# Edge batches of a graph layer: POOL held at every second batch, residual rows and comparisons moved, index tables loaded in two parts

### What does this kernel compute?

```python
xn  = layernorm(x)
msg = relu(xn[src] + edge_attr)                  # 106250 x 256
agg = zeros_like(xn).at[dst].add(msg)            # sums by destination
...
q, k, v = split(xn @ W_qkv + b_qkv, 3)           # q and k centred
kv  = k2.T @ v                                   # k2: normalized squares of k
t2  = (q2 @ kv) / sqrt(N)
mix = (v + t2) @ W_out + b_out
...
```

### What does the change do?

The index tables are loaded in three parts instead of two: 96 rows, 7 rows and the last row (before: 103 rows and the last). POOL gathers only batch 0 inside the first stage; batch 1 is gathered at the start of the edge stage. Ahead of every even batch POOL also waits until the first add of the batch before has been done, which needs that batch's rows to have landed. On DVE the comparisons of a batch are made one by one ahead of the single adds of the batch before it, and these adds wait for the sums on PE of the batch before. The residual rows come behind the adds and the additions into the node sums. Several waits that other waits imply are left out.

```diff
--- before.py
+++ after.py
@@ -252,10 +252,11 @@
 
             for n in range(2):
                 load(n)
-            body = (NB - 1) * EB
+            body, even = (NB - 1) * EB, NB // 16 * 16
             t = lambda name: A[name]
             for to, name in ((dsti, "dst"), (srci, "src")):
-                sp.dma_start(to[0:NB - 1, :], t(name)[0:body].rearrange("(b i) -> b i", i=EB)).then_inc(tab_in, 16)
+                sp.dma_start(to[0:even, :], t(name)[0:even * EB].rearrange("(b i) -> b i", i=EB)).then_inc(tab_in, 16)
+                sp.dma_start(to[even:NB - 1, :], t(name)[even * EB:body].rearrange("(b i) -> b i", i=EB)).then_inc(tab_in, 16)
                 sp.dma_start(to[NB - 1:NB, :], t(name)[LAST:E].rearrange("(b i) -> b i", i=EB)).then_inc(tab_in, 16)
             load(2)
             sp.dma_start(wqkv[:, :, :], t("L0_mix_W_qkv").rearrange("(b p) n -> p b n", p=128)).then_inc(w_in, 16)
@@ -331,8 +332,7 @@
                 store(n)
             pool.wait_ge(src_ready, 2)
             pool.wait_ge(xn_st, 16 * (NG + 1))
-            for b in range(2):
-                gather(k, pool, b, b)
+            gather(k, pool, 0, 0)
 
         @block.vector
         def _(dve):
@@ -360,7 +360,7 @@
                 last.then_inc(xn_dve, 1)
 
             def table_floats():
-                dve.wait_ge(tab_in, 16 * 4)
+                dve.wait_ge(tab_in, 16 * 6)
                 dve.tensor_copy(dstf[:, :], dsti[:, :]).then_inc(tab_f, 1)
                 dve.tensor_copy(srcf[:, :], srci[:, :]).then_inc(tab_f, 1)
 
@@ -533,8 +533,8 @@
     ea_in = [sem(f"edge_attr_in{h}") for h in three]
     xt_in = [sem(f"rows_in_{h}") for h in two]
     r_out = [sem(f"residual_out{h}") for h in two]
-    added, relu_done, sel_done, win_full, evac = (sem(n) for n in (
-        "edges_added", "relu_done", "select_done", "window_full", "window_added"))
+    added, relu_done, win_full, evac = (sem(n) for n in (
+        "edges_added", "relu_done", "window_full", "window_added"))
     kp_full, kb_done, k2_done, rs_done, k4_done, kv_used = (sem(n) for n in (
         "key_psum_full", "key_done", "key_squared_done", "row_scaled_done", "key_fourth_done", "key_rows_used"))
     kx_copied, kx_turned, kxt_copied, norm_std, kw_full, kw_ready = (sem(n) for n in (
@@ -543,6 +543,8 @@
         "query_value_full", "query_squared_done", "query_fourth_done", "query_norm_done", "queryT_full", "queryT_done",
         "mix_full", "residual_done"))
     stray_full, stray_out = sem("strays_summed"), sem("strays_copied")
+    add_begun = sem("first_edges_added")
+    RUN = 2
     P1, P2 = 1, PT + 5
     FIN = PT + 3
 
@@ -601,26 +603,30 @@
 
         @block.gpsimd
         def _(pool):
-            for b in range(2, NB):
-                pool.wait_ge(added, b - 1)
+            for b in range(1, NB):
+                if b >= 2:
+                    pool.wait_ge(added, b - 1)
+                if b % RUN == 0:
+                    pool.wait_ge(add_begun, b)
                 gather(k, pool, b, b % 2)
 
         @block.vector
         def _(dve):
-            def select(b):
-                h = b % 2
-                if b >= 2:
-                    dve.wait_ge(win_full, b - 1)
-                for e in range(EK):
-                    last = dve.tensor_scalar(SEL[h][:, e, :], k.iota[:, :], k.dstp[:, b, e:e + 1], None, ALU.is_equal)
-                last.then_inc(sel_done, 1)
+            def select(b, e):
+                dve.tensor_scalar(SEL[b % 2][:, e, :], k.iota[:, :], k.dstp[:, b, e:e + 1], None, ALU.is_equal)
 
             def add(b):
                 ea, ga = EA[b % 3], GA[b % 2]
                 dve.wait_ge(ea_in[b % 3], 16 * (b // 3 + 1))
                 dve.wait_ge(g_in[b % 2], 16 * EK * (b // 2 + 1))
+                if b > 0:
+                    dve.wait_ge(win_full, b)
                 for e in range(EK):
+                    if b + 1 < NB:
+                        select(b + 1, e)
                     last = dve.tensor_tensor(ea[:, e, :], ga[:, e, :], ea[:, e, :], ALU.add)
+                    if e == 0:
+                        last.then_inc(add_begun, 1)
                 last.then_inc(added, 1)
 
             def into_tiles(b):
@@ -696,13 +702,14 @@
                 dve.drain()
                 dve.tensor_tensor(RT[h][0:v, :], RT[h][0:v, :], QV[t % 3][0:v, C:2 * C], ALU.add).then_inc(r_done, 1)
 
+            for e in range(EK):
+                select(0, e)
             for b in range(NB):
-                select(b)
-                if is_tile(b - P2 - 2):
-                    residual(b - P2 - 2)
                 add(b)
                 if b > 0:
                     into_tiles(b - 1)
+                if is_tile(b - P2 - 2):
+                    residual(b - P2 - 2)
                 if is_tile(b - P1):
                     key(b - P1)
                 if is_tile(b - P1 - 1):
@@ -787,25 +794,19 @@
             pe.matmul(STRAY[0:1, 0:1], k.stray_col[:, :], k.ones[:, 0:1], start=True, stop=True).then_inc(stray_full, 1)
 
             def scatter(b):
-                pe.wait_ge(sel_done, b + 1)
                 pe.wait_ge(relu_done, b + 1)
-                if b >= 2:
-                    pe.wait_ge(evac, b - 1)
                 for e in range(EK):
                     last = pe.matmul(WINP[b % 2][:, 0:C], SEL[b % 2][:, e, :], EA[b % 3][:, e, :], start=e == 0, stop=e == EK - 1)
                 last.then_inc(win_full, 1)
 
             def keys(t):
                 v, h = rows_of(t), t % 2
-                if t >= 2:
-                    pe.wait_ge(kb_done, t - 1)
                 for c in range(CB):
                     last = pe.matmul(KP[h][0:v, 0:C], k.XNT[:, t, c, 0:v], k.wk[:, c, :], start=c == 0, stop=c == CB - 1)
                 last.then_inc(kp_full, 1)
 
             def key_sums(t):
                 v, h = rows_of(t), t % 2
-                pe.wait_ge(rs_done, t + 1)
                 pe.wait_ge(k4_done, t + 1)
                 first, done = t == 0, t == PT - 1
                 for q in range(CB):
@@ -843,8 +844,6 @@
             def query_turns(t):
                 v, h = rows_of(t), t % 2
                 pe.wait_ge(q2_done, t + 1)
-                if t >= 1:
-                    pe.wait_ge(q2t_done, t)
                 for c in range(CB):
                     last = pe.transpose(QTP[:, c * NP:c * NP + v], Q2[h][0:v, c * 128:(c + 1) * 128], k.ident[0:v, 0:v])
                 last.then_inc(qt_full, 1)
@@ -854,8 +853,6 @@
                 pe.wait_ge(q2t_done, t + 1)
                 if t == 0:
                     pe.wait_ge(stray_out, 1)
-                if t >= 2:
-                    pe.wait_ge(r_done, t - 1)
                 for c in range(CB):
                     last = pe.matmul(TP[h][0:v, 0:C], Q2T[h][:, c, 0:v], KW[:, c, :], start=c == 0, stop=c == CB - 1)
                 last.then_inc(t_full, 1)
```

### What did one profiled run look like?

One profiled execution on the slowest core, in us unless ns is written; L12 is line 12 of the kernel. 1 busy time (PEld: TensorE's weight loads), 2 busy tenths in 40 slices (PEclk: granted clock), 3 DMA queues, 4 the chain that ended last, 5 costly groups with the idle time before them and its releaser, 6 DMA issues. The chain is left out here.

```text
span 2460.0 us, 36477 instructions
## 1 busy us (share of the span) xinstructions
PE 1804.6 (73%) x10110; PEld 1446.8 (59%) x10111; DVE 1231.5 (50%) x3939; ACT 802.9 (33%) x1670; POOL 1148.2 (47%) x1123
## 2 busy tenths in 40 slices
PE   2257777676677777777769887724199999999992
PEld 2245555555454545454448776624178888888882
DVE  3555565565555555555535445633144554454451
ACT  2222222222223222232314546312144444444441
POOL 0367777777776666676600002357712222222221
PEclk9578788888888898999889995566599999999996
DMA  5366666666666666666645006579423223223224
GB/s 160 123 228 218 197 234 215 210 220 204 210 205 209 201 220 201 206 218 210 208 130 161 1 0 195 156 189 269 124 42 47 43 47 47 43 47 47 43 43 122
DMA packets 186297, 362.49 MB, mean 147 GB/s; under 512 B 41332, under 2 KB 135537, under 8 KB 172763
## 3 DMA queue, kind: packets, MB, share of 16 engines
q1 hardware_dynamic: 99264, 199.22, 24.7%
q0 software_dynamic: 74144, 155.59, 24.0%
q10 hardware_dynamic: 12795, 6.60, 1.4%
HBM read 292.91 MB, written 74.69 MB: 149 GB/s over the span
## 5 line engine op out<-in xcount | busy, mean ns | idle before, releaser
L187 POOL DMA_INDIRECT gathered<-xn_rows,src_table x832 | 813.2, 977 | 326.3 <-issue 258.6
L795 PE MATMUL bank<-edge_attr,dst_select 128*128 128x256 f32 x1664 | 515.4, 478 | 300.1 <-issue 290.5
L795 PEld LDWEIGHTS bank<-edge_attr,dst_select 128*128 128x128 f32 x1664 | 400.8, 247 | 411.7 <-issue 325.6
L1816 PE MATMUL bank<-rowsT_parts,expert_weights 128*128 128x256 f16 x3564 | 409.4, 274 | 10.2 <-issue 6.4
L623 DVE TENSOR_TENSOR edge_attr<-gathered,edge_attr 128x256 f32<-128x256 f32 x832 | 288.5, 417 | 218.6 <-DMA gathered<-xn_rows,src_table 215.3
L1783 POOL DMA_INDIRECT output_rows<-expert_out,token_index x108 | 167.5, 1551 | 475.4 <-DVE token_index L1936 446.9
L1816 PEld LDWEIGHTS bank<-rowsT_parts,expert_weights 128*128 x3564 | 346.8, 98 | 59.1 <-issue 18.1
L720 ACT ACTIVATE edge_attr<-edge_attr 128x2048 f32<-128x2048 f32 x104 | 198.7, 1910 | 453.2 <-DVE edge_attr L623 453.2
L1829 PE MATMUL bank<-expert_weights,gated_parts 128*128 x1836 | 209.3, 273 | 0.6 <-DVE gated_parts L1931 0.6
L1923 DVE SCALAR_TENSOR_TENSOR gated<-bank,silu 128x512 f32<-128x512 f32 x216 | 120.7, 559 | 163.6 <-ACT silu L1861 162.6
L1829 PEld LDWEIGHTS bank<-expert_weights,gated_parts 128*128 128x128 f16 x1836 | 179.5, 98 | 21.7 <-issue 0.9
(11 more groups left out here) (274 smaller groups left out, 2055.6 us busy)
## 6 DMA issues: line engine op xcount, KB each, us to landing
edge_attr<-in_edge_attr SPq DMA_DIRECT2D x104, 1024.0 KB, 5.4
dispatched_rows<-empty_row SPq DMA_DIRECT2D x2, 7410.0 KB, 36.1
rows<-dispatched_rows SPq DMA_DIRECT2D x55, 260.0 KB, 2.7
gathered<-xn_rows,src_table POOLq DMA_INDIRECT x832
raw_weights<-in_L_ffn_w SPq DMA_DIRECT2D x16, 640.0 KB, 5.2
out<-output_rows SPq DMA_DIRECT2D x1, 6250.0 KB, 22.8
rows_in<-xn_rows SPq DMA_DIRECT2D x48, 128.0 KB
rows_in<-in_x SPq DMA_DIRECT2D x48, 128.0 KB
```

What stands on the lines that cost most here:

```text
L187: pool.indirect_dma_start(out=k.GA[h][:, e, :], out_offset=None, in_=k.xn_d[:, :], in_offset=bass.IndirectOffsetOnAxis(ap=k.src[:, b, e:e ...
L795: last = pe.matmul(WINP[b % 2][:, 0:C], SEL[b % 2][:, e, :], EA[b % 3][:, e, :], start=e == 0, stop=e == EK - 1)
L1816: last = pe.matmul(bank[:, jj * TT:(jj + 1) * TT], w(e, wp, at + b * step, 128), X16[h][:, xp, b, :], start=n == 0, stop=n == 3 * CB - 1)
```

### How long did it take before?

| what | value |
|---|---|
| time, median of 3 runs | 2454.19 us (2451.24 to 2457.95) |
| the profiled execution: its time, its span | 2461.92 us, 2460.0 us |
| busy: PE, DVE, ACT, POOL | 1804.6, 1231.5, 802.9, 1148.2 us |
| first gather of the edge stage starts at | 101.54 us |
| adds of batch 2 start, adds of batch 52 start | 149.35 us, 665.49 us: (665.49 - 149.35) / 50 = 10.32 us a batch |
| adds of batch 103 (the last) start | 1246.14 us: (1246.14 - 665.49) / 51 = 11.39 us a batch |
| mean granted clock of TensorE, as a share of full, 149.3 to 665.4 us and 665.4 to 1246.1 us | 0.83 and 0.89 |

### Did it help?

The kernel now needs 9.0% more time.

The changed kernel takes 2675.74 us (median of 10 runs, 2671.69 to 2694.24), the kernel before beside it 2459.39 us (10 runs). The ratio is 1.0896, 95% interval 1.0872 to 1.0921: 216 us slower.

A forecast was written before the change was run, and what follows sets the result against it. The prediction took POOL's gathers, held after every two batches, to pace the first half and the adds' chain the second. Its terms, +59 + 6 - 20 - 6 = +39 us, gave 2490 us, range 2455 to 2520.

The forecast's parts named there:

- +59 us in the first half of the batches: Edge stage, first half: POOL, issuing only two batches in a row, loses 1.2 us on each of 50 batches.
- +6 in the second: Edge stage, second half: residual's 0.9 us and mix's 1.0 us leave the chain, 1.6 us enter; about +6 us.
- -26 in the opening: Start of kernel: 20 us off for the table load, about 6 us for one batch less gathered ahead of the barrier.
- POOL's loop: Edge stage: 16 x 1.25 us of gathers plus 1.9 + 0.3 + 0.4 + about 0.4 us; 23.0 us per two batches.
- The adds' loop: Edge stage: adds wait for the previous batch's sums; 2.8 + 1.6 + 1.9 + 5.1 and hand-overs, 11.7 us, 10.3 at full clock.
- The 20 us taken off for the table load: Opening: the load keeping DVE idle for 29.24 us spreads over more DMA engines, taken as 20 us saved.

The follow-up runs named there:

- the hold in the old order: Kernel before plus the new opening and POOL's new wait, DVE's order of comparisons, residual rows and adds unchanged: 2620.32 us, 1.0653 of the kernel before.

### Why was the prediction wrong: two waits closed one loop, and the forecast had priced them apart?

**The measured outcome.** The change costs 216 us (2676 us against 2459) because of two waits in the edge stage: POOL's wait (the hold), at every second batch, until the rows of the batch before have landed and its adds have begun, and the adds' wait until PE has summed the batch before. With both taken out (the second by a third buffer of selection matrices) the kernel takes 2443 us (one run) instead of 2676. With POOL's wait alone taken out it takes 2541 us, with the adds' wait alone taken out 2584 us. The adds' wait alone thus costs 97 us over 2443 and the hold alone 141, so the loss cannot be laid on one of them. Against the loss the new opening gives 39 us: alone on the kernel before, it takes 2422 us.

**Direction and where.** The forecast added up +59 us in the first half of the batches, +6 in the second and -26 in the opening, +39 us, and said 2490 us, range 2455 to 2520. Measured by the starts of POOL's gathers it is 50 x (13.06 - 10.42) = +132 us and 50 x (13.76 - 11.24) = +126 us, and -39 us for the opening: +219 us, against 216 by the times. The direction was right, the size was not, and the second half, on which it put next to nothing, lost 126 us.

**The step that failed.** The forecast worked out two loops, each by itself: POOL's, 16 gathers, landing and hand-over, 23.0 us for two batches or 11.5 each, and the adds', from one batch's comparisons and adds over ReLU and sums to the next, 11.7 us. It priced the first half with the first of them alone, (11.5 - 10.32) x 50 = +59 us, let the second stand beside it, and never added up a path through both. But the hold ties them together: the adds of the even batch wait for landed rows, the adds of the odd batch wait for the sums of the even batch, and POOL waits for the adds of the odd batch. The path through all three is 8 gathers 10.2 + landing 2.2 + the chain of one batch 12.8 + hand-over 1.4 = 26.6 us for two batches in the first half, and 27.3 us in the second. That is 13.3 and 13.7 us a batch; the means measured are 13.06 and 13.76. The odd batch's own gathers, 10 us, lie beside this path and help nothing. Following one turn through all the engines, and at each wait the branch that ends last, would have found this loop.

**The terms were small as well.** Each loop alone was longer than worked out. POOL's loop, measured with the hold and without the adds' wait, has a pace of 12.36 us in the first half (12.02 in the old order of DVE) and 12.52 in the second, not 11.5: a turn of two batches in the first half is 24.2 us in the median (24.7 in the mean), 21.0 for 16 gathers, 1.9 for the landing and 1.4 for the hand-over, where the forecast had 20.0, 1.9 and 1.1. Gathers that run beside the alternating comparisons and adds take up to 1.29 us there, not 0.95. The adds' loop, measured with the adds' wait and without the hold, has a pace of 12.50 us in the first half, not 11.7. Its sums take 6.0 us there on average, where the forecast took 5.1, and that is a matter of TensorE's clock. Busy time and granted clock (PEclk) of the sums, in two stretches of the kernel before (the columns are the stretch, its length, PE, weight load, DVE, ACT and POOL busy, PEclk, DMA share, GB/s):

```profile
307.92:311.60 3.68, 3.68 (x18) 3.27 (x18) 2.02 (x10) 0.85 (x3) 2.77 (x4) 1.00 0.93 367
821.02:826.10 5.08, 5.08 (x17) 4.29 (x18) 0.70 (x5) 0.86 (x4) 3.86 (x5) 0.71 0.36 104
```

and in the changed kernel:

```profile
330.70:337.00 6.30, 6.30 (x17) 5.13 (x18) 0.00 (x0) 0.75 (x3) 1.75 (x2) 0.58 0.22 62
```

The 16 matmuls of one batch take 3.7 us with a granted clock of 1.00, the full 2.4 GHz, where they follow other matmuls without a gap; 5.1 us at 0.71, where PE had been idle for 2.75 us; and 6.3 us at 0.58, most of the time at 1.2 GHz, where PE had been idle for 5.2 us. The forecast took the 5.1 us of a batch of the kernel before. The longer waits of the change leave PE idle for longer ahead of the sums, so the chain in this turn is 1.2 us longer than the one that was read.

**What each part is worth.** The slower of the two loops alone has a pace of 12.50 us in the first half and 12.52 in the second; with both waits it is 13.06 and 13.76. Joining the loops is thus worth 50 x 0.56 + 50 x 1.24 = 90 us. The loops that were taken too short are worth 50 x (12.50 - 11.5) + 50 x (12.52 - 11.5) = 101 us, and the opening gave 13 us more than was taken off. With the forecast's +39 us that makes 39 + 90 + 101 - 13 = +217 us.

**The second half.** The forecast set 11.5 us here too, against 11.39, and held that the residual rows (0.9 us) and the mix (1.0 us) leave the chain as the comparisons (1.6 us) enter, and so that little changes. Without the hold that is nearly so: 11.67 us a batch against 11.27 with the old order and the new opening. With the hold it is 13.76. The hold does this in the old order as well, 13.67 us, where the adds wait for the residual rows: what matters is that some chain from the adds of one batch to the adds of the next runs through the hold's turn. With that chain cut by the third buffer it is 12.52 us.

**The opening.** It gave 39 us, where 26 were taken off. The 20 us taken off for the table load were 30: the first gather starts at 71.37 us instead of 101.54 us, and DVE's wait of 29.24 us is gone entirely. With the new opening alone on the kernel before, the first gather of batch 2 starts at 94.56 us instead of 132.43 us, 37.9 us earlier; so 7 of the other 9 us lie in the first two batches, where one batch less is gathered ahead of the barrier.

The kernel before shows how the table came in, in two microseconds in which, by the issues, nothing but index tables was on its way (columns as above):

```profile
29.00:31.00 2.00, 0.00 (x0) 0.00 (x0) 0.00 (x0) 0.00 (x0) 0.00 (x0) 1.00 0.06 27
```

The DMA share is 0.06, about what one busy engine of 16 gives, at 27 GB/s. The Trainium skill, page "DMA: Bandwidth & Descriptors", section "Why a DMA increments its semaphore by 16 and not by 1", says that a transfer is spread over the largest number of engines, up to 16, that divides the slowest dimension of both its sides; by that, an estimate, 103 rows, a prime, go to one engine and 96 rows to 16. The share of 0.06 and the wait that vanished agree with that; that the 96 rows used 16 engines is not shown.

**The comparisons between the adds.** They are no part of the loss as such. With both waits taken out, putting the comparisons in one row ahead of the adds costs 102 us (2545 us against 2443), because 92 of the 832 gathers on POOL then take 2.53 to 3.75 us instead of 0.95, and POOL sets the pace. Against the new opening alone with the old order, 2422 us, 22 us remain: eight gathers take 10.53 us beside the alternation and 10.08 us in the old order, where the comparisons stand behind the additions into the node sums, away from the adds. In the first half eight gathers take 10.61 us against 10.05 and the pace is 10.91 us against 10.35, in each case the gathers and the 0.30 us to the next one: 0.56 us more, or +28 us for 50 batches. In the second half the pace is 11.13 against 11.27, -7 us. That the gathers are the whole of the 22 us is argued from these means of one run and not shown by a run of its own; it also bounds what the moved residual rows and the waits that were left out can cost.

**What stays open.** In the second half rows land later than in the first (median 2.57 us against 1.89 us after the last issue, over the 27 batches of each half whose comparisons waited for them). With the adds' wait taken out and the hold kept the median is 1.9 us in both halves, so the second half as such does not do it; with the hold in the old order it is 4.3 us for the even batches of the second half. No run tells whether the loads of the next edge rows, which start in the same stretch, cause it.

### What carries over to other kernels?

When a change adds a wait between two engines that already wait for each other, follow one turn from an instruction back to itself over all engines and add up what lies on it; the slower of the separate loops is only a lower bound (12.50 us a batch here, against 13.06 and 13.76 measured). Ask for every producer that is held until its consumer has begun what the consumer itself waits for. A buffer more at the consumer or no hold at the producer each opens the loop, and here it took both to get the time back. Read the price of each step in the changed rhythm where a run can show it: the sums took 6.0 us and not 5.1 once PE waited longer ahead of them.

### What did the runs show of the hardware?

A gather on POOL takes 0.95 us in the median of every kernel here. When DVE ran eight comparisons and eight adds in two rows without a gap, 92 of 832 gathers took 2.53 to 3.75 us. Whenever one of these had begun, it ended 0.8 us after the end of the eighth add. In the same kernel, gathers that began more than 1.1 us into the adds took at most 1.2 us. Where comparisons and adds alternate, the longest gather of the changed kernel took 1.36 us. In the kernel before, which seldom has the comparisons directly ahead of the adds, 2 of 832 took over 2 us, both where it does, and they too ended 0.8 us after the adds.

The Trainium skill, page "SBUF — State Buffer", section "SBUF: two separate sides", says that some operations of DVE hold, for the whole instruction, a port pair that GpSimd (POOL) needs to write descriptors, and that GpSimd is blocked until DVE lets go. The common end fits a block rather than a sharing, but here the block lasts through a row of instructions and not only one. That the block goes away when the instructions alternate is what the two kernels that differ in this order alone add; which of DVE's two operations holds the port, and why gathers that begin later are not blocked, is not shown.
